# First group's order, slot clearing, bias sums and routing sums rearranged in a token tower with linear attention and routed experts

**Profiler page.** How to read it: one execution, slowest core, us unless ns; L and a number is a source line. 1 busy time by engine, 2 the same in 40 slices (tenths; PEclk the granted TensorE clock), 3 DMA queues, 4 the chain that set the end, 5 groups by cost and what they waited for, 6 DMA issues and landing times.

```text
span 1464.1 us, 24385 instructions
## 1 busy us (share of the span) xinstructions
PE 1395.4 (95%) x8204; PEld 1205.2 (82%) x8205; DVE 1037.8 (71%) x1973; ACT 720.3 (49%) x1373; POOL 437.2 (30%) x368
## 2 busy tenths in 40 slices
PE   3999999999999999999998999999999699999996
PEld 3899999999999999999786778887888477777775
DVE  3677877877877877887887977787463366666664
ACT  2565566565565565565233836677432133333332
POOL 5422122122122122143286713434036022112212
PEclk9999999999999999999999999999899899999999
DMA  7200100100100100000243720000714322222121
GB/s 200 110 1 30 44 1 30 43 0 29 43 0 29 43 0 29 30 1 1 72 146 135 228 84 23 27 29 7 294 64 144 116 36 32 33 36 36 29 36 22
DMA packets 35700, 83.89 MB, mean 57 GB/s; under 512 B 5344, under 2 KB 25440, under 8 KB 32320
## 3 DMA queue, kind: packets, MB, share of 16 engines
q1 hardware_dynamic: 24720, 62.48, 11.9%
q0 software_dynamic: 10928, 20.73, 6.7%
HBM read 54.08 MB, written 20.72 MB: 51 GB/s over the span
## 4 chain that ended last, share of the span: by engine, by line
PE 88%; DVE 4%; ACT 3%; DMA 2%; issue 1%; POOL 0%; POOLq 0%; DVEq 0%; ACTq 0%
PE bank L688 21%; PE bank L690 20%; PE bank L689 20%; PE bank L979 13%; PE bank L869 4%; PE bank L987 2%; PE bank L682 1%; PE bank L834 1%; PE bank L675 1%; PE bank L860 1%; ACT hTr L1082 1%; DMA wall<-in_we 1%; PE bank L840 1%; DVE hTl L1455 1%; ACT hTh L1085 1%
## 5 line engine op out<-in xcount | busy, mean ns | idle before, releaser
L1455 DVE TENSOR_TENSOR hTl<-hTr,hTh 128x512 fp32r<-128x512 f32 x192 | 201.9, 1075 | 71.4 <-ACT hTh L1085 71.3
L688 PE MATMUL bank<-w2h,hTh 128*128 128x256 f32 x768 | 221.4, 288 | 2.2 <-DVE w2l L1455 1.6
L506 POOL TENSOR_TENSOR ares<-an,rows_mem 128x1024 f32<-128x1024 f32 x24 | 85.6, 3568 | 455.4 <-DVE an L1423 454.9
L690 PE MATMUL bank<-w2h,hTl 128*128 128x256 f32 x768 | 217.2, 283 | 0.0
L689 PE MATMUL bank<-w2l,hTh 128*128 128x256 f32 x768 | 217.1, 283 | 0.0
L1082 ACT ACTIVATE hTr<-bank,colv 128x512 f32<-128x512 f32 x192 | 131.9, 687 | 162.4 <-PE bank L690 161.1
L979 PE MATMUL bank<-wall,xT 128*128 x608 | 196.5, 467 | 12.7 <-issue 12.7
L979 PEld LDWEIGHTS bank<-wall,xT 128*128 128x128 f32 x608 | 110.9, 192 | 63.6 <-issue 14.7
L688 PE MATMUL bank<-aTh,w1h 128*128 128x512 f32 x384 | 150.0, 391 | 0.1
L689 PE MATMUL bank<-aTl,w1h 128*128 128x512 f32 x384 | 149.7, 390 | 0.0
L690 PE MATMUL bank<-aTh,w1l 128*128 128x512 f32 x384 | 149.5, 389 | 0.0
(11 more groups left out here) (268 smaller groups left out, 3378.0 us busy)
## 6 DMA issues: line engine op xcount, KB each, us to landing
wall<-in_we SPq DMA_DIRECT2D x6, 2176.0 KB, 15.7
w1r<-in_w1T SPq DMA_DIRECT2D x6, 1024.0 KB, 4.9
w2r<-in_w2T SPq DMA_DIRECT2D x6, 1024.0 KB, 4.8
slots_x<-rows_mem POOLq DMA_DIRECT2D x38, 130.0 KB, 5.1
xs<-slots_x SPq DMA_DIRECT2D x38, 130.0 KB, 2.5
hnTh<-hnh SPq DMA_DIRECT2D x32, 128.0 KB, 2.0
hnTl<-hnl SPq DMA_DIRECT2D x32, 128.0 KB, 2.1
tok_hl<-stg POOLq DMA_DIRECT2D x16, 256.0 KB, 2.4
```

Of the source, the lines that this page charges most:

```text
L506: pool.tensor_tensor(ares[b][:], an[b][:], ln1row[:, 0, ds(l * D, D)].unsqueeze(1).to_broadcast([P, GT, D]), ALU.mult)\
L688: pe.matmul(dst, wh, xh, start=first, stop=False, skip_group_check=shared)
L690: return pe.matmul(dst, wl, xh, start=False, stop=last, skip_group_check=shared)
L1455: dve.tensor_tensor(part, whole, high_part, ALU.subtract).then_inc(ok, 1)
```

**Timings so far.**

- time, median of 3: 1467.68 us (1465.85 to 1468.67)
- the profiled execution: 1465.85 us, span 1464.1 us
- TensorE busy: 1395.4 us (95%)
- VectorE busy: 1037.8 us (71%)
- ScalarE busy: 720.3 us (49%)
- GpSimd busy: 437.2 us (30%)
- mean granted TensorE clock: 0.984
- the slot stages start on TensorE at: 1152.38 us
- token x key feature products on TensorE: 802.04 to 852.38 us, 2.77 us for a token tile where nothing waits

**Task.**

```python
x = emb_table[source]
for i in range(6):
    heads = einsum('bld,hkd->blhk', x, Wq[i]).reshape(B, L, 256)
    a1 = layernorm(heads @ Wo[i].T + x, ln1_w[i], ln1_b[i])
    h = relu(a1 @ ff_w1[i].T + ff_b1[i])              # 1024 wide
    x = layernorm(h @ ff_w2[i].T + ff_b2[i] + a1, ln2_w[i], ln2_b[i])
y = layernorm(x)                                      # no weights
q, k, v = y @ Wq, y @ Wk, y @ Wv                      # 16 heads of 64
qp = exp(dn*q @ P.T - |dn*q|**2/2 - rowmax) + 1e-4    # 64 features
kp = exp(dn*k @ P.T - |dn*k|**2/2 - max over all) + 1e-4
x = x + ((qp @ (kp.T @ v)) / (qp @ kp.sum(tokens))) @ Wo + bo
y = layernorm(x)
probs = softmax(y @ wr.T + rb)                        # 7 experts, best 2, scores rescaled
expert(g, u, d) = (silu(y @ g.T) * (y @ u.T)) @ d.T   # 704 wide
x = x + expert(shared) + sum over the two chosen experts of score * expert(e)
```

**Modification.** At the start VectorE makes the first group's low part before it waits for the second gather; ScalarE computes one square root at the very start, and the first group's root stands ahead of the second group's copies. The rows that clear `slots_x` (now 40 tiles, from a tile of their own) are stored by GpSimd from inside the first five blocks. The low part of the query features' weights is made by VectorE in four pieces. The attention bias is added per group of four tiles, in other places. In the routing, running sums over tiles and experts double their reach in each step, the whole chain up to the positions stands ahead of shared product 7, and TensorE makes the counts ahead of one shared down product. Declarations are cut below where they only resize a tile.

```diff
...
 LG = 4
+ZS = 2
+ZN = (NL - 1) * NG * ZS
...
         bank = [ctx.enter_context(nc.psum_tensor(f"bank{i}", [P, 512], F32)) for i in range(8)]
-        slots_x = nc.dram_tensor("slots_x", (NR * P, DX), F32, kind="Internal").ap()
+        slots_x = nc.dram_tensor("slots_x", (ZN * P, DX), F32, kind="Internal").ap()
         tok_hl = nc.dram_tensor("tok_hl", (T, 2 * D), F32, kind="Internal").ap()
...
         hn = beneath(("hn", [P, NT * D]), dt=F32)
+        zero = beneath(("zero", [P, DX]), dt=F32)
         hx = sb("hx", [P, NT * DX])
...
         rows(4 * KD * P)
-        zero = rows(3 * PW)
         sq = [rows(HALF) for i in range(2)]
...
         xT1 = [sb(f"xT1_{i}", [P, KD, P]) for i in range(2)]
+        run = beneath(("run", [P, 8 + NT, 8]), dt=F32)
         lg = sb("lg", [P, NT, 8])
...
         ones = sb("ones", [P, P])
-        tot = sb("tot", [P, NT + 1, 8])
+        tot = sb("tot", [P, 8 + NT, 8])
         pos = sb("pos", [P, NT, 8])
...
         ended = sb("ended", [P, NR, NE - 1])
-        nun = sb("nun", [P, 8])
-        off = sb("off", [P, 9])
+        nun = sb("nun", [P, 12])
+        offr = sb("offr", [P, 12])
+        off = offr[:, 3:12]
         offs = sb("offs", [P, 9])
...
             sp.wait_ge(h2_ok, NT + 2)
-            sp.wait_ge(zero_in, 16 * (NR + 1))
+            sp.wait_ge(zero_in, 16 * (ZN + 1))
             for e in range(2, NE):
...
+            pool.memset(zero[:], 0.0).then_inc(kset, 1)
+            pool.wait_ge(kset, 1)
+            pool.iota(zero[:, D:D + 1].bitcast(I32), [[1, 1]], base=T, channel_multiplier=1).then_inc(kset, 1)
+            pool.wait_ge(kset, 2)
+            pool.dma_start(out[T:T + P, :], zero[:, 0:D]).then_inc(zero_in, 16)
+
             with pool.Fori(0, NL - 1) as l:
...
                     residual(l, l * NG + u, u % 2)
+                    for k in range(ZS):
+                        pool.dma_start(slots_x[ds(l * (NG * ZS * P) + (u * ZS + k) * P, P), :], zero[:]).then_inc(zero_in, 16)
...
             tower_output(NG - 1)
-            pool.wait_ge(ares_ok, NL * NG)
-            pool.memset(zero[:], 0.0).then_inc(kset, 1)
-            pool.wait_ge(kset, 1)
-            pool.iota(zero[:, D:D + 1].bitcast(I32), [[1, 1]], base=T, channel_multiplier=1).then_inc(kset, 1)
             def stage_tokens(t, b):
...
-            def add_bias(first, n):
-
-                at = hres[:, first * D:(first + n) * D].rearrange("p (t n) -> p t n", t=n)
-                pool.tensor_tensor(at, at, rowv[:, 2:3, :].to_broadcast([P, n, D]), ALU.add).then_inc(bo_ok, 1)
+            def add_bias(g):
+
+                at = hres[:, g * GT * D:(g + 1) * GT * D].rearrange("p (t n) -> p t n", t=GT)
+                pool.tensor_tensor(at, at, rowv[:, 2:3, :].to_broadcast([P, GT, D]), ALU.add).then_inc(bo_ok, 1)
...
                     pool.wait_ge(lnb_ok, t // GT + 1)
-                if t == NT - GT:
-                    pool.wait_ge(wp_evac, 8)
-                    pool.tensor_tensor(wpql[:], wpq, wpqh[:], ALU.subtract).then_inc(wpql_ok, 1)
                 stage_tokens(t, t % 2)
-            add_bias(0, 6)
+                if t in (GT - 1, 2 * GT - 1, NT - 1):
+                    add_bias(t // GT if t < NT - 1 else 2)
...
-            pool.wait_ge(kset, 3)
-            for i in range(NR):
-                pool.dma_start(slots_x[i * P:(i + 1) * P, :], zero[:, 0:DX]).then_inc(zero_in, 16)
-            pool.dma_start(out[T:T + P, :], zero[:, 0:D]).then_inc(zero_in, 16)
-            add_bias(6, 5)
-            add_bias(11, 5)
-
             pool.wait_ge(kc_ok, 2)
...
                 weighted_sum(0, j)
+                if j == 1:
+                    add_bias(3)
             pool.wait_ge(sh_in, 16)
...
-            pool.wait_ge(zero_in, 16 * (NR + 1))
+            pool.wait_ge(zero_in, 16 * (ZN + 1))
             pool.wait_ge(io_ok, 6)
...
             pe.wait_ge(wql_ok, 4)
-            pe.wait_ge(wpql_ok, 1)
+            pe.wait_ge(wpql_ok, 4)
             pe.wait_ge(wo_in, 16)
...
                 shared_gate(n)
-                shared_down(n - 2)
                 if n == 6:
...
                     pe.matmul(cb[:, P:2 * P], ones[:], hv, start=True, stop=True).then_inc(cnt_done, 1)
+                shared_down(n - 2)
             pe.wait_ge(slots_ok, 1)
...
+            act.wait_ge(cst_ok, 4)
+            act.activation(lnsd[:, 0:1], eps_t[:, 0:1], ACT.Sqrt)
             act.wait_ge(vec_in, 16)
-            act.wait_ge(cst_ok, 4)
             turned_x(0, 0, 0, 0)
+            root(ln1_step, 0, 0, std1)
             turned_x(0, 1, 1, 0)
-            root(ln1_step, 0, 0, std1)
             turned_a(0, 0, 0, 0)
...
             embed(0)
+            low_x(0)
             embed(1)
-            low_x(0)
             split(w1_in, 0, w1r, w1h, w1h_ok, w1l, w1_ok)
...
                 dve.wait_ge(lnb_std, g + 1)
+                if g == 0:
+                    dve.wait_ge(zero_in, 16 * (ZN + 1))
                 dve.reciprocal(lnrs[:, g * GT:(g + 1) * GT], lnsd[:]).then_inc(lnb_step, 1)
...
                                   spread(dg[hf][:]), ALU.subtract).then_inc(ddk_ok, 1)
+
+            def low_query_features(q):
+                at = (slice(None), q // 2, slice(q % 2 * HALF, (q % 2 + 1) * HALF))
+                dve.tensor_tensor(wpql[at], wpq[at], wpqh[at], ALU.subtract).then_inc(wpql_ok, 1)
...
             dve.memset(kacc[:], 0.0).then_inc(kacc_ok, 1)
+            dve.wait_ge(wp_evac, 8)
             for j in range(4):
                 key_exponent(6, j)
+                low_query_features(j)
             for j in range(3):
...
             dve.sem_inc(h2_ok, 2)
-            dve.wait_ge(bo_ok, 3)
             dve.wait_ge(kc2_ok, 2)
...
                     features(0, j - 2)
+            dve.wait_ge(bo_ok, NG)
             with dve.Fori(1, NT // 2) as i:
...
             step(dve.tensor_scalar(iou8[:], io8[:], float(P), None, ALU.mult))
-            step(dve.memset(tot[:, 0, :], 0.0))
-            step(dve.memset(off[:], 0.0))
+            step(dve.memset(tot[:, 0:8, :], 0.0))
+            step(dve.memset(run[:, 0:8, :], 0.0))
+            step(dve.memset(nun[:, 0:4], 0.0))
+            step(dve.memset(offr[:, 0:4], 0.0))
             shared_product(6)
             shared_low(5)
+            dve.wait_ge(cnt_done, 1)
+            step(dve.tensor_copy(tot[:, 8:8 + NT, :], cb[:, P:2 * P].rearrange("p (t e) -> p t e", e=8)))
+            for src, dst, k in ((tot, run, 1), (run, tot, 2), (tot, run, 4), (run, tot, 8)):
+                step(dve.tensor_tensor(dst[:, 8:8 + NT, :], src[:, 8:8 + NT, :], src[:, 8 - k:8 + NT - k, :], ALU.add))
+            step(dve.tensor_tensor(over[:], tot[:, 7 + NT, :].unsqueeze(2).to_broadcast([P, 8, MU]),
+                                   iou8[:].unsqueeze(1).to_broadcast([P, 8, MU]), ALU.is_gt))
+            step(dve.tensor_reduce(nun[:, 4:12], over[:], AX.X, ALU.add))
+            for src, dst, k in ((nun, offr, 1), (offr, nun, 2), (nun, offr, 4)):
+                step(dve.tensor_tensor(dst[:, 4:12], src[:, 4:12], src[:, 4 - k:12 - k], ALU.add))
+            step(dve.tensor_scalar(offs[:], off, float(P), None, ALU.mult))
+            step(dve.tensor_tensor(pos[:], cb[:, 0:P].rearrange("p (t e) -> p t e", e=8), tot[:, 7:7 + NT, :], ALU.add))
+            step(dve.tensor_tensor(pos[:], pos[:], offs[:, 0:8].unsqueeze(1).to_broadcast([P, NT, 8]), ALU.add))
+            shared_product(7)
+            shared_low(6)
             shared_output(0)
-            dve.wait_ge(cnt_done, 1)
-            counts = cb[:, P:2 * P].rearrange("p (t e) -> p t e", e=8)
-            for t in range(NT):
-                step(dve.tensor_tensor(tot[:, t + 1, :], counts[:, t, :], tot[:, t, :], ALU.add))
-                if t == NT // 2 - 1:
-                    shared_product(7)
-                    shared_low(6)
-            shared_product(8)
-            shared_low(7)
-            step(dve.tensor_tensor(over[:], tot[:, NT, :].unsqueeze(2).to_broadcast([P, 8, MU]),
-                                   iou8[:].unsqueeze(1).to_broadcast([P, 8, MU]), ALU.is_gt))
-            step(dve.tensor_reduce(nun[:], over[:], AX.X, ALU.add))
-            for e in range(8):
-                step(dve.tensor_tensor(off[:, e + 1:e + 2], off[:, e:e + 1], nun[:, e:e + 1], ALU.add))
-            step(dve.tensor_scalar(offs[:], off[:], float(P), None, ALU.mult))
-            step(dve.tensor_tensor(pos[:], cb[:, 0:P].rearrange("p (t e) -> p t e", e=8), tot[:, 0:NT, :], ALU.add))
-            step(dve.tensor_tensor(pos[:], pos[:], offs[:, 0:8].unsqueeze(1).to_broadcast([P, NT, 8]), ALU.add))
-            shared_product(9)
-            shared_low(8)
             for k in range(2):
...
             dve.tensor_copy(sloti[:], slotf[:].rearrange("p k t -> p (k t)")).then_inc(hx_ok, 1)
-            shared_product(10)
-            shared_low(9)
+            for n in (8, 9, 10):
+                shared_product(n)
+                shared_low(n - 1)
             ne1 = NE - 1
```

**Estimate beforehand.** TensorE, busy for 95% of the span, was taken as the bound. Gains of 5 us (start), 3.5 (tokens times key features) and 8.8 (routing) less 2.5 of costs made 15 us: 1452.5 us, range 1446 to 1461.

**Outcome.** The kernel now needs 0.85% less time.

The changed kernel takes 1455.21 us (median of 4, 1452.92 to 1455.81) against 1466.76 us of the kernel before on the same chip: ratio 0.9915, 95% interval 0.9897 to 0.9932. The profiled executions have spans of 1453.5 and 1464.1 us. The forecast was 1452.5 us with 1446 to 1461 as its range: the total lies in the range, 11.5 us less where 15 were forecast. The parts of the sum are another matter.

What follows compares the result with a forecast made beforehand.

Steps and rivals of the forecast that it cites:

- the routing: Routing: slots ready sooner and the last weight piece landing faster, plus a shorter TensorE wait; 8.8 us gain in the sum.
- the doubling sums: Routing: they replace 25 small additions and no longer wait for the shared output; slots 8 to 9 us sooner.
- the landing of the last 640 KB: Routing: last weight piece, asked for with the queue nearly empty, lands in 3.5 us instead of 11.3; gain 7.8 us.
- The last gate product: Routing: TensorE's wait for a late low part, put at 1 us more gain.
- The stage that multiplies tokens with key features: Without 38 slot stores and bias sums it ends near 848.6 instead of 852.4; 3.5 us gain.
- a second cause: Tokens times key features: bias sums stretched a VectorE addition from 1.22 to 4.04 us; their removal shares the 3.5 us.
- the start: Before the first blocks: VectorE's low part and ScalarE's root come earlier; 5 us gain after part is lost again.
- The chain up to the first normalisation: Start: low part near 16.7 us instead of 19.65, root no longer waiting; first normalisation some 6 us sooner.
- the split of the hidden layer: Start: GpSimd's row sums, fixed in time by a transfer, fall on it; some 6 us sooner counted as 5.
- The costs of 2.5 us: Four key-stage splits of 0.69 us each, third bias sum among the queries, 40 block stores; about 2.5 us lost.

**Why the prediction held in its total and where its sum was wrong.**

**The main cause of the 11.5 us is the routing, as forecast.** The slots of the tokens come from a chain of small VectorE steps; 32 scatters by GpSimd follow, and the first expert's weights are asked for only after them, ahead of the last piece in the same queue. The new routing made the slots ready 9.0 us sooner, where 8 to 9 were forecast, and 7.4 us of kernel time came from them. By the two traces 4.1 us of this are a wait for TensorE's shared output that the chain no longer stands behind, 2.5 the doubling sums (seven additions and a copy for 24 additions; the forecast counted 25), and 2.4 two shared products that VectorE now makes after the chain; no run has one of the three alone. With the routing part alone in the old kernel the stretch from the shared expert's start to the first product on the slots fell from 114.96 to 107.86 us, and the kernel took 1459.7 against 1464.6 us; in its trace the start came 1.1 us later and the stage ahead of the shared expert took 2.9 us longer, neither of which the routing touches. In the changed kernel the stretch fell by 7.4; 8.8 were forecast. Mis-sized was the landing of the last 640 KB: 3.5 us were estimated from a nearly empty queue and 5.32 were measured, since the 1536 KB piece issued at 1119.73 us needs 13.4 us and was on its way for another 2.2 us. The last gate product came 1.5 us sooner, for which 1 was put.

**The stage that multiplies tokens with key features gained 3.2 us; 3.5 were forecast** (the forecast's own ends, 852.4 and 848.6, lie 3.8 apart). With the 38 clearing stores back in their old place the stage took 49.99 instead of 47.20 us and a token load 7.96 us, so they are 2.8 us of it. The forecast counted the GpSimd bias sum that stretched a VectorE addition from 1.22 to 4.04 us beside them as a second cause; at most 0.4 us are left for it, and the old kernel with only its routing changed, which keeps stores and bias sums there, took 49.54 us, so no cost of the bias sum is shown.

**The step that failed is the start: 5 us of gain were forecast and 3.3 us of loss came.** The chain up to the first normalisation was read rightly (25.83 us instead of 31.43, 5.6 us sooner where 6 were forecast). The forecast saw that GpSimd's row sum stands at a fixed time and collides with the split of the hidden layer, and priced this at about 1 us. It was the whole gain and more. Row sum and first residual sums take some 9 us of GpSimd from 39 to 40 us on, because the row sum waits for a 384 KB transfer that is issued only after the last gather; VectorE's two-input operations and its cast stand still beside them. Before, three low parts met these sums and lost 3.5 us. With the change two low parts lost 3.3 us, the split of the second weights 2.3, and the second group's four low parts 5.2.

The collisions have a second price, which the forecast did not name: TensorE runs out of work sooner and then waits for the same split of the second weights, and its granted clock falls. The table shows both (all in us): how long TensorE stood idle ahead of its first product with the second weights, the start of that product, the time of the 48 products from there to the turning of the second group's rows, and the start of TensorE's weight product for the second block.

| kernel | TensorE idle before | first product with the second weights | the 48 products | second block's weight product |
|---|---|---|---|---|
| before | 1.56 | 53.30 | 5.86 | 106.98 |
| changed | 4.33 | 50.59 | 11.78 | 110.24 |
| changed, GpSimd's fill of the clearing tile moved ahead of its wait | 5.62 | 51.89 | 7.70 | 107.23 |
| changed, fill and clearing stores in their old place | 5.61 | 52.54 | 8.14 | 108.34 |
| changed, old order of the first group | 2.60 | 54.68 | 5.86 | 108.35 |
| before, with only the routing changed | 1.54 | 54.42 | 5.86 | 108.09 |
| changed, fill early and row sum not waiting for the late transfer | none | 50.73 | 5.84 | 104.20 |

- The order alone wins nothing. With the clearing back in its old place the start differs from the kernel before only in the order; the first product comes 0.8 us sooner, and the 48 products behind it lose 2.3 us to the clock (0.60 from 50 to 55 us, where it was 1.00 before).
- Order and fill together made the loss, 110.24 and 110.51 us in two executions. GpSimd fills the clearing tile and stores the spare rows for 2.4 us between its sums; with the block stores behind them this moved the second group's sums to 53.87 us, beside four low parts that took 7.7 instead of 2.5 us. With the fill moved ahead of GpSimd's wait these took 2.48 us.
- With the wait for the late transfer taken off the row sum as well, TensorE had work without a gap, the clock stayed at 1.00, and the kernel took 1449.05 us, against 1454.81 for the changed one on the same chip. Against the kernel before, the start is then 2.8 us sooner: a little over half of the 5 us that the forecast had booked, and it needed one more wait to be moved.
- How much of the 107 to 108 us in the middle is chance of one execution is open: the kernel before and the one with only its routing changed have the same start and differ by 1.1 us, as they do already at the first normalisation (31.43 and 32.54).

**The costs of 2.5 us did not come.** The five blocks with the 40 stores took 549.97 us against 550.00, the end of the last block and the keys with four more splits 0.6 us less, the queries with the third bias sum 164.42 against 164.41 us. The splits took 0.69 to 0.93 us each, where VectorE had stood idle for 0.71 us in each step.

The total came out near the forecast by luck, as errors cancelled in part. Against the sum, 8.3 us were too much at the start, 1.4 in the routing and 0.3 in the token products; 2.5 us of costs were not there, and 3.2 us came that no term of the sum named: 1.6 in a stage whose clock differs between executions, 1.0 in the slot tiles and 0.6 in the keys, the last two without a cause shown. That leaves the 10.6 us between the two traces.

The Trainium skill, page "SBUF — State Buffer", says in the section "Who interferes with whom" that a VectorE instruction with two SBUF inputs contends with a GpSimd instruction that reads SBUF, and in the section "SBUF: two separate sides" that whichever starts first gets the shared ports for its whole instruction. By that rule, the trace agrees: the low part of the second weights went from 2.29 to 4.63 us beside GpSimd's sums, and the additions of key features were 1.22 us while GpSimd only issued stores. The section "Who interferes with whom" also says that a cast can take the shared ports in its fast modes; the cast of the second weights took 3.37 us beside a sum and 1.21 us otherwise.

**What to carry to other kernels.**

Work that is brought forward is worth what lies behind it: before a gain at the start is booked, follow it to the next thing with a fixed time (here GpSimd sums that waited for a transfer which only the end of the tower needs) and move that first. Look too at the engine that then waits longer: here TensorE's longer idle time cost 1.8 to 2.3 us of slower clock behind it. A chain of tiny steps costs little by itself and much by what it releases: 9 us on slots were worth 7.4 because 32 scatters, a queue in order and 4 MB of weights hang on them. Most of the 9 us came from what no longer stood ahead of the chain, and 2.5 from fewer steps. Stores that only clear memory are free in a stage without transfers on its path (40 of them cost nothing in the blocks) and cost 2.8 us beside loads that are waited for.

**What the runs showed of the hardware that was not expected.**

GpSimd's and VectorE's hold on each other goes either way, and small shifts decide it. With GpSimd's sum starting 0.3 us after four low parts of VectorE (53.77 and 54.04 us), these took 2.48 us together and the sum took 5.61; starting 1.4 us after them (52.48 and 53.87) it took 2.38, and they took 7.71.

TensorE's clock costs several us of chance in one stage. The granted clock from 1020 to 1060 us was 0.87 in the profiled execution before, 0.91 in the changed kernel and 0.79 with the routing alone, a share of the time at 1.2 instead of 2.4 GHz; before it fell, TensorE had twice stood idle for 1.34 us at the end of the attention loop, waiting for ScalarE. Windows of these three kernels in this order (busy time and number of instructions by engine, then the granted clock, DMA share and GB/s):

```profile
1020.00:1060.00 40.00, 38.66 (x216) 34.08 (x215) 18.53 (x83) 17.55 (x27) 5.75 (x17) 0.87 0.61 254
```

```profile
1020.00:1060.00 40.00, 38.66 (x226) 34.05 (x225) 19.88 (x86) 17.89 (x27) 5.18 (x17) 0.91 0.65 272
```

```profile
1020.00:1060.00 40.00, 38.66 (x195) 34.27 (x194) 15.62 (x71) 16.16 (x24) 5.80 (x17) 0.79 0.58 242
```

The stage that was 20.61 us before took 18.97 in both executions of the changed kernel and 23.55 with the routing alone. The same stage, untouched by their edits, took 18.96 to 22.08 us in the other four traces. A stage of one trace should not be credited with 1.6 us when it can differ by this much on its own.
